# Reordering the first experts' stage, and four smaller edits, in a fused decoder, mixture and slot-attention kernel

## The edit

- Context statistics: the first two groups go ahead of the loop over pairs, and each later one stands between the gating product and the wait for the down projection. The scaling of group p stands behind the Silu of pair p.
- The output bias times the keep mask is added to `X` by GpSimd, two passes per group of 512 elements, where VectorE had four small instructions.
- Both choices work on the exponentials: the largest is 1 by construction, so its reduction and the division of all of them go; the sum and its reciprocal (first experts) follow after the choice is announced.
- No barrier stands ahead of the last experts; TensorE, VectorE and ScalarE wait for the counters that they need.
- The output is stored in eight DMAs, each when its group is complete.

```diff
 def pool_rest(pool, own):
-            prime(pool, "a_rstd")
-            steps(pool, own, [(lambda n, u: ln_rstd(pool, own, "a", 0, n, n, u, True), 0)], 8)
+            prime(pool, "a_rstd", "x_biased")
+            def bias_x(n, u):
+                own(pool.tensor_tensor(tile4(3, u), beside(ROW["b_out"]), bc(group_of(keep, n), C), ALU.mult))
+                pool.tensor_tensor(group(X, n), group(X, n), tile4(3, u), ALU.add).then_inc(S("x_biased"), 1)
+            steps(pool, own, [(bias_x, 0), (lambda n, u: ln_rstd(pool, own, "a", 0, n, n, u, True), 1)], 10)
...
 def route(dve, own, e, ...):
             own(dve.tensor_reduce(ra, L, AX_X, ALU.max))
-            tt(pr_, L, bc(ra, e), ALU.subtract).then_inc(S("route_shifted"), 1)
-            dve.wait_ge(S("route_exp"), 1 if pos else 2)
-            own(dve.tensor_reduce(rb, pr_, AX_X, ALU.add))
-            own(dve.reciprocal(rc, rb))
-            own(tt(pr_, pr_, bc(rc, e), ALU.mult))
-            for m, i, oh, src in ((m1, i1, h1_, pr_), (m2, i2, h2_, t_)):
-                own(dve.tensor_reduce(m, src, AX_X, ALU.max))
-                own(tt(oh, src, bc(m, e), ALU.is_equal))
-                own(tt(oh, oh, idx, ALU.mult))
-                own(dve.tensor_reduce(i, oh, AX_X, ALU.min))
-                own(tt(oh, idx, bc(i, e), ALU.is_equal))
-                if m is m1:
-                    own(stt(t_, oh, -4.0, pr_, ALU.mult, ALU.add))
+            tt(ex, L, bc(ra, e), ALU.subtract).then_inc(S("route_shifted"), 1)
+            dve.wait_ge(S("route_exp"), turn)
+            own(stt(h1_, ex, 1.0, idx, ALU.is_equal, ALU.mult))
+            own(dve.tensor_reduce(i1, h1_, AX_X, ALU.min))
+            own(tt(h1_, idx, bc(i1, e), ALU.is_equal))
+            own(stt(t_, h1_, -4.0, ex, ALU.mult, ALU.add))
+            own(dve.tensor_reduce(m2, t_, AX_X, ALU.max))
+            own(tt(h2_, t_, bc(m2, e), ALU.is_equal))
+            own(tt(h2_, h2_, idx, ALU.mult))
+            own(dve.tensor_reduce(i2, h2_, AX_X, ALU.min))
+            own(tt(h2_, idx, bc(i2, e), ALU.is_equal))
...
 def dve_rest(dve, own):
             def add_output(n, u):
-                for q in range(TPG):
-                    j = n * TPG + q
-                    own.do(stt(one(X, j), ROW["b_out"], keep[:, ds(j, 1)], one(X, j), ALU.mult, ALU.add))
-                own.sync()
+                after(dve, "x_biased", n)
                 after(dve, "y", n)
...
             dve.nop().then_inc(S("picked"), 1)
+            own(dve.tensor_reduce(rd, pb, AX_X, ALU.add))
+            own(dve.reciprocal(m1, rd))
+            own.do(tt(m2, m2, m1, ALU.mult))
...
+            dve.wait_ge(s_ctxk, 16)
+            ctx_stats(0)
+            ctx_stats(1)
             for p in range(E0 // 2):
...
                 tt(ring[1][u][:], ring[0][u][:], bank[2 + u][:], ALU.mult).then_inc(S("gated"), 1)
+                if p + 2 < NG:
+                    ctx_stats(p + 2)
                 dve.wait_ge(S("down"), 2 * p + 1)
                 dve.tensor_copy(OT[:, 2 * p], ...).then_inc(S("out_even"), 1)
-                if p == 0:
-                    dve.wait_ge(s_ctxk, 16)
-                (bn_stats and bn_aggr of context group p)
...
             route(dve, own, E1, ...)
...
-            phase_end(dve, 7)
+            after(dve, "zT_high_kept", NG - 1)
+            after(dve, "zT_kept", NG - 1)
             prime(dve, "y_added")
             prime(dve, "prod", lead=2 * FC)
...
 def act_rest(act, own):
             for p in range(E0 // 2):
-                if p:
-                    scale_ctx(p - 1)
                 act.wait_ge(S("gate"), p + 1)
...
                 act.activation(ring[0][u][:], bank[u][:], ACT.Silu).then_inc(S("silu"), 1)
+                scale_ctx(p)
                 act.wait_ge(S("down"), 2 * p + 2)
                 act.activation(OT[:, 2 * p + 1], ...).then_inc(S("out_odd"), 1)
-            scale_ctx(NG - 1)
...
 def pe_rest(pe, own):
-            phase_end(pe, 7)
+            after(pe, "updated_kept", ITERS * NG - 1)
+            after(pe, "gelu", ITERS * NG - 1)
+            after(pe, "z_zT", nth(ITEMS, "KAMF") - 1)
+            for name in ("zT_high_kept", "zT_kept", "w_high_kept", "w_low_kept"):
+                after(pe, name, NG - 1)
...
 def _(sp):
-            sp.wait_ge(s_phase, 4 * (LAST - 1))
-            sp.dma_start(out, X[:]).then_inc(s_out, 16)
-            sp.wait_ge(s_out, 16)
+            for n in range(NG):
+                js = slice(n * TPG, (n + 1) * TPG)
+                sp.wait_ge(S("y_added"), 2 + (n + 1) * E1)
+                sp.dma_start(out[:, js], X[:, js]).then_inc(s_out, 16)
+            sp.wait_ge(s_out, 16 * NG)
```

More of the change, by code:

```diff
@@ L280, in program @@
         block = ctx.enter_context(nc.Block())
-        LAST = 8
+        LAST = 7
         KINDS = "K" * NG + "N" * NG + ("A" * NG + "M" * NG) * ITERS + "F" * NG
@@ L330, in steps, with group_of @@
                 step(n)
+        def group_of(col, n):
+            return col[:, ds(n * TPG, TPG)]
         def group(buf, n):
@@ L533, in pool_rest, with route @@
             phase_end(pool, 7)
[L534 to L543, removed]
+        def route(dve, own, e, turn):
+            tt, stt = dve.tensor_tensor, dve.scalar_tensor_tensor
+            L, ex, h1_, h2_, t_ = (b[:, :, 0:e] for b in (lg, pb, oh1, oh2, tmpE))
             idx = iotaE[:, 0:e].unsqueeze(1).to_broadcast([P, NT, e])
             own(dve.tensor_reduce(ra, L, AX_X, ALU.max))
-            tt(pr_, L, bc(ra, e), ALU.subtract).then_inc(S("route_shifted"), 1)
-            dve.wait_ge(S("route_exp"), 1 if pos else 2)
-            own(dve.tensor_reduce(rb, pr_, AX_X, ALU.add))
-            own(dve.reciprocal(rc, rb))
-            own(tt(pr_, pr_, bc(rc, e), ALU.mult))
-            for m, i, oh, src in ((m1, i1, h1_, pr_), (m2, i2, h2_, t_)):
-                own(dve.tensor_reduce(m, src, AX_X, ALU.max))
-                own(tt(oh, src, bc(m, e), ALU.is_equal))
-                own(tt(oh, oh, idx, ALU.mult))
-                own(dve.tensor_reduce(i, oh, AX_X, ALU.min))
-                own(tt(oh, idx, bc(i, e), ALU.is_equal))
-                if m is m1:
-                    own(stt(t_, oh, -4.0, pr_, ALU.mult, ALU.add))
+            tt(ex, L, bc(ra, e), ALU.subtract).then_inc(S("route_shifted"), 1)
[9 more added lines that the diff above has]
+            own(tt(h2_, idx, bc(i2, e), ALU.is_equal))
         def dve_rest(dve, own):
@@ L580, in keep_logits @@
                     .then_inc(S("logits_kept"), 1)
-            steps(dve, own, [(add_output, 0), (lambda n, u: keep_logits(n, n, u, E0), 2)], 24)
+            steps(dve, own, [(add_output, 0), (lambda n, u: keep_logits(n, n, u, E0), 2)], 16)
             phase_end(dve, 3)
-            route(dve, own, E0, True)
+            route(dve, own, E0, 1)
             dve.nop().then_inc(S("picked"), 1)
+            own(dve.tensor_reduce(rd, pb, AX_X, ALU.add))
+            own(dve.reciprocal(m1, rd))
+            own.do(tt(m2, m2, m1, ALU.mult))
             dve.wait_ge(S("folded"), 2)
@@ L623, in dve_rest, with ctx_stats @@
             phase_end(dve, 5)
+            def ctx_stats(n):
+                u = n % 2
+                for q in range(TPG):
+                    own.do(dve.bn_stats(bnx[:, u * TPG + q], ctxk[:, n * TPG + q]))
+                own.sync()
+                for q in range(TPG):
+                    last = dve.bn_aggr(mvx[:, n * TPG + q], bnx[:, u * TPG + q])
+                last.then_inc(S("ctx_stats"), 1)
+            dve.wait_ge(s_ctxk, 16)
+            ctx_stats(0)
+            ctx_stats(1)
             for p in range(E0 // 2):
@@ L749, in dve_rest @@
             dve.wait_ge(S("logits_kept"), 2 + 2 * NG)
[L750 to L754, removed]
+            route(dve, own, E1, 2)
+            own(tsc(ra, m2, 1.0, None, ALU.add))
+            own(dve.reciprocal(m1, ra))
+            own(tt(m2, m2, m1, ALU.mult))
             own.do(tt(oh1[:, :, 0:E1], oh1[:, :, 0:E1], bc(m1, E1), ALU.mult))
@@ L786, in dve_rest @@
                 own.end(NG, E1 * TPG)
-            phase_end(dve, 8)
+            phase_end(dve, 7)
         def act_rest(act, own):
@@ L957, in act_rest @@
             act.preload_act_table(ACT.Silu)
-            phase_end(act, 7)
+            after(act, "router", 2 * NG - 1)
+            after(act, "zT_kept", NG - 1)
             prime(act, "ffn_silu")
@@ L968, in act_rest @@
                         act.activation(ring[f][e % 2][:], bank[f][:], ACT.Silu).then_inc(S("ffn_silu"), 1)
-            phase_end(act, 8)
+            phase_end(act, 7)
         def pe_rest(pe, own):
@@ L1196, in pe_rest @@
                 down(n, E1 - 1)
-            phase_end(pe, 8)
+            phase_end(pe, 7)
         @block.sync
```

## The program it belongs to

```python
x = x + decoder(ln(x), cond, ctx)          # 64 recurrent steps, output bias b_out where not stopped
x = x + ffn0(ln(x))                        # 16 experts, top 2 by softmax, 8 places per expert and batch
x = x + slots(cond, ctx_normed, ln(x))     # 3 rounds of slot attention
x = x + ffn1(ln(x))                        # 8 experts of 256 hidden, top 2, weights made to sum to 1

# ffn0, its experts:
gate_probs = softmax(x @ w_router);  top_k_probs, ei = top_k(gate_probs, 2)
h = silu(einsum(xin, w_gate)) * einsum(xin, w_fc);  o = einsum(h, w_proj)
y = sum(top_k_probs * o[ei, pos])
# ffn1:
scores = softmax(x @ router_w.T);  w, idx = top_k(scores, 2);  w = w / sum(w)
out = sum over e of cw[:, e] * (silu(x @ wg[e].T) * (x @ wu[e].T)) @ wd[e].T
# slots takes layernorm(ctx), which here is computed beside the first experts
```

## The kernel as it stood

| what | value |
|---|---|
| median of three runs | 1292.93 us (1292.37 to 1293.51) |
| the profiled execution, its own time | 1292.31 us |
| its span | 1290.4 us |
| mean granted TensorE clock | 0.724 |
| busy: TensorE, VectorE, ScalarE, GpSimd | 79%, 63%, 43%, 44% |
| first experts' stage | from 575.9 to 642.5 us of the span |
| last experts' products | from 989.7 us |

### One profiled run, no edit

How to read it: one execution, slowest core, us unless ns; L and a number is a source line. 1 busy time by engine, 2 the same in 40 slices (tenths; PEclk the granted TensorE clock), 3 DMA queues, 4 the chain that set the end, 5 groups by cost and what they waited for, 6 DMA issues and landing times.

```text
span 1290.4 us, 32747 instructions
## 1 busy us (share of the span) xinstructions
PE 1018.2 (79%) x10207; PEld 804.8 (62%) x10207; DVE 817.6 (63%) x3173; ACT 557.6 (43%) x1662; POOL 569.8 (44%) x1124
## 2 busy tenths in 40 slices
PE   2799999999999886665475376666756999999997
PEld 1777777677777666541054254545445888888886
DVE  7655555555555547673388898999984555555554
ACT  5533333333333334352355687878864222222221
POOL 4199877777777614101116848485792000000000
PEclk9855555555555556557688587787866999999999
DMA  4000000000000000100030000000000000000001
GB/s 171 1 1 0 0 0 0 0 0 0 0 0 0 0 25 25 65 1 0 13 151 1 1 2 1 2 1 2 1 1 1 1 0 0 0 0 0 0 0 65
DMA packets 2869, 17.12 MB, mean 13 GB/s; under 512 B 896, under 2 KB 1024, under 8 KB 1920
## 3 DMA queue, kind: packets, MB, share of 16 engines
q1 hardware_dynamic: 2816, 16.52, 3.3%
HBM read 14.42 MB, written 2.10 MB: 13 GB/s over the span
## 4 chain that ended last, share of the span: by engine, by line
PE 26%; DVE 12%; POOL 8%; issue 3%; ACT 1%; DVEq 0%; POOLq 0%; ACTq 0%
PE bank L1183 14%; PE bank L1176 9%; DVE bn L428 2%; DVE R L720 2%; POOL rs L441 2%; POOL rs L512 1%; POOL ring L521 1%; DVE mv L432 1%; DVE ring L708 1%; POOL nm L439 1%; POOL ve L440 1%; PE bank L1107 1%; DVE attn_top L697 1%; DVE ring L685 1%; POOL ve L511 0%
## 5 line engine op out<-in xcount | busy, mean ns | idle before, releaser
L1183 PE MATMUL bank<-zT_high_,weights_halves 128*128 x512 | 165.0, 404 | 11.0 <-ACTq L305 11.0
L968 ACT ACTIVATE ring<-bank 128x512 f32<-128x512 f32 x128 | 76.6, 599 | 220.3 <-PE bank L1183 220.3
L1626 PE MATMUL bank<-awb,W1B 128*128 128x4 f16 x4096 | 150.2, 167 | 0.5 <-DVE awb L1492 0.5
L1626 PEld LDWEIGHTS bank<-awb,W1B 128*128 128x128 f16 x4096 | 131.1, 105 | 24.3 <-issue 21.7
L1567 ACT ACTIVATE h<-bank,b_h 128x32 f32<-128x32 f32 x128 | 36.7, 287 | 232.9 <-PE bank L1641 232.9
L782 DVE TENSOR_TENSOR ring<-ring,bank 128x512 f32<-128x512 f32 x128 | 88.1, 688 | 72.4 <-ACT ring L968 37.9
L1176 PEld LDWEIGHTS bank<-W1B,ring 128*128 128x128 f32 x1024 | 122.9, 192 | 4.3
L1176 PE MATMUL bank<-W1B,ring 128*128 128x128 f32 x1024 | 123.3, 275 | 0.0
L1495 DVE TENSOR_REDUCE nmax<-bank 32x1 f32<-32x64 f32 x128 | 27.2, 212 | 133.9 <-PE bank L1647 133.9
L770 DVE SCALAR_TENSOR_TENSOR X<-bank,R,X 128x128 f32 x256 | 72.1, 344 | 62.1 <-PE bank L1176 62.1
L1183 PEld LDWEIGHTS bank<-zT_high_,weights_halves 128*128 128x128 f32 x512 | 92.9, 190 | 28.0 <-issue 11.1
(11 more groups left out here) (348 smaller groups left out, 2401.3 us busy)
## 6 DMA issues: line engine op xcount, KB each, us to landing
X<-x_dram SPq DMA_DIRECT2D x4, 512.0 KB, 5.9
R<-ctxT_dram SPq DMA_DIRECT2D x1, 2048.0 KB, 12.8
R<-ctx_tok_dram SPq DMA_DIRECT2D x1, 2048.0 KB, 8.0
R<-condb_dram SPq DMA_DIRECT2D x1, 2048.0 KB, 8.8
W1B<-wgu_dram SPq DMA_DIRECT2D x1, 2048.0 KB, 13.3
out_dram<-X SPq DMA_DIRECT2D x1, 2048.0 KB, 6.3
W1B<-wgf_dram SPq DMA_DIRECT2D x1, 1024.0 KB, 5.3
W1B<-wdn_dram SPq DMA_DIRECT2D x1, 1024.0 KB, 15.2
```

What stands on the lines that cost most here:

```text
L968: act.activation(ring[f][e % 2][:], bank[f][:], ACT.Silu).then_inc(S("ffn_silu"), 1)
L1183: last = mm(ps, wgu2[w_][:, e, at:at + P], zT2[z_][:, ds(n * 512, 512)], start=(i == 0), stop=(i == 2))
L1626: last = mm(psC[g][:, 4 * p:4 * p + 4], EWp[i][:, g * (BG // 2) + p, :], awb[g][:, 2 * p:2 * p + 2, :].rearrange("p b k -> p (b k)"), star ...
```

## On the chip

Change in run time: -3.6%.

| what | before | after |
|---|---|---|
| median | 1292.65 us (1291.1 to 1293.51) | 1246.18 us (1244.54 to 1246.91) |
| ratio | | 0.964, 95% interval 0.9623 to 0.9657 |
| profiled execution: its time, its span | 1292.31 us, 1290.4 us | 1244.54 us, 1242.8 us |
| busy: TensorE, VectorE, ScalarE, GpSimd | 79%, 63%, 43%, 44% | 81%, 65%, 45%, 47% |
| first experts' stage, granted clock in it | 66.6 us, 0.68 | 29.8 us, 0.90 |

What follows compares the result with a forecast made beforehand. The prediction took four stretches bound by chains of waits across engines, and the store, as what the change acts on. Its terms, -35 - 3 - 5 - 3 + 3 = -43, led from 1292.9 to 1250 us, range 1240 to 1263.

Steps and rivals of the forecast that it cites:

- First experts: First experts' stage: seven turns shorten from 8.0 to 3.3 us and the closing scaling leaves the end, -35 us.
- closing scaling: End of the first experts' stage: the last context scaling, about 2.7 us, leaves the end; counted within the -35 us.
- The clock: First experts' stage: dense TensorE work keeps the higher clock; at the lower clock a turn is about 5, gain -24.
- First choice of experts: First choice: five vector passes of 0.69 us each leave it, -3 us.
- Output bias moved to GpSimd: Bias stage: two GpSimd passes of 1.31 us ahead of rstd work, near 5.4 us a group against 5.25, +3 us.
- VectorE's saved passes: Bias stage: the passes VectorE no longer makes were not on that loop.
- Last choice and last experts: Last choice into last experts: the barrier goes, but the first up projection waits for primes behind the choice, -5 us.
- the idle time that would go: TensorE's idle time around the last choice: of 11.01 us about 5 go.
- The forward product: Last experts: only the first gate product moves forward once the barrier goes, within the -5 us.
- Store in eight parts: Output store: seven of eight groups leave early, the last 256 KB lands in about 3 us instead of 6.3, -3 us.

## Review

### Why the prediction came out right

The forecast was 1250 us, within 1240 to 1263; 1246.18 was measured. It was added up from one term for each edit; the terms measured below are lengths of the stages in one trace before and one after.

**First experts: -35 us forecast, -36.8 measured in the trace.** This is the main cause. Given the new order of this stage and nothing else, the kernel before took 1256.31 us instead of 1292.51. In the old order, VectorE made the statistics of a context group behind the down projection and bank copy of its own pair; the root on GpSimd, the scaling on ScalarE, and the next Silu and gating stood one behind another after that. The chain in the trace before, behind the bank copy of the seventh pair (629.79 to 630.48 us):

```profile
630.40 0.86 DVE L638 BATCH_NORM_STATS2 bnx<-R 128x6 f32<-128x128 f32 x4
...
632.07 1.04 POOL L482 TENSOR_TENSOR rsx<-sdx,mhalf 128x4 f32<-128x4 f32 x1
...
634.33 0.57 ACT L872 ACTIVATE ring<-bank 128x512 f32<-128x512 f32 x1
```

The scaling stands between the last two. The forecast had turns going from 8.0 to 3.3 us and a closing scaling of 2.7 us leaving the end; in the traces the seven turns went from 7.73 us on average to 3.12, which is 32.3 us, and the end lost 4.1, as the last statistics and root left it too. The first products, 0.4 us shorter, make up the rest. Of the two moves, the statistics carry the gain: put back behind the copy in the kernel after, they cost 40.5 us (1286.72 us), while the scaling alone put back ahead of the Silu cost 7.7 us (1253.92 us), its turn being 1.15 us longer.

**The clock.** The forecast expected a denser TensorE to keep the higher clock, and it did: the stage's granted clock went from 0.68 to 0.90, and the same 96 records took 26.3 us where they took 37.6. The Trainium skill (TensorE: Matmul & The Clock Gate, "What's actually happening") holds that the throttled state is the default and activity releases it; the traces agree, with these clocks. The clock is not the cause by itself. With the old order and each gate and fc product done twice, the clock was 0.83 and a turn 7.1 us, some 4 us less over the seven turns, which the doubled first products took back: the kernel took 1292.89 us, no gain at the end. But the new order needs the clock for its full gain: with before's products at the lower clock, a 2.08 us down projection and 3.46 us of gate and fc products, a turn would be near 5.5 us, and some 16 of the 36.8 us would be missing. That is an estimate; the new order at the lower clock was not run.

**First choice of experts, with five vector passes fewer: -3 forecast, -2.5 measured.** VectorE finished its passes 3.3 us earlier relative to its start (11.9 to 8.6 us), but TensorE's counting product began only 2.3 us earlier (12.0 to 9.7): it now stood behind a folded-weight product that waited for ScalarE.

**Output bias moved to GpSimd: +3 forecast, -0.4 measured, the wrong sign.** The step that failed is the price of GpSimd's two passes, taken as 1.31 us each and 5.4 us a group with the rstd work, above the stage's pace of 5.25. The multiply of two broadcast operands took 1.04 us and the add 1.27, so a group came to 5.2 us, the pace that the stage already had. With the bias back on VectorE the kernel took 1244.09 us, the same ratio to before within the intervals (0.9638 against 0.964, with some 2.8 us open either way), and two groups took 10.35 us instead of 10.42. That VectorE's saved passes were not on the loop, as the forecast had it, agrees with this.

**Last choice and last experts, without the barrier between them: -5 forecast, -2.7 measured.** The mechanism was right: only the first gate product moved ahead; TensorE made one product and then idled 3.31 us for the primes (initial credits of counters) that stand behind VectorE's choice. The mis-sized term is the idle time that would go, about 5 us of 11. TensorE's work without gaps began 7.85 us after the choice's first pass instead of 10.75, which is 2.9 us. The forward product brought nothing on top: before, eight products ran in the 7.2 us ahead of the first down projection, after it seven in 7.35 us, since the higher clock came about 5.2 us after that work began instead of 3.6. With the primes moved ahead of the choice the kernel took 1241.43 us, about 3.5 us less than the change by ratio, and its first down projection came 4.2 us earlier in the trace: the barrier's removal was worth about this much more than the change takes.

**Store in eight parts: -3 forecast, -4.6 measured** for the tail behind the last vector instruction: a part of 256 KB lands in 2.0 us (the median of the eight) where 2 MB took 6.3, and no engine drain stands ahead of the issue (0.1 us after the last addition instead of 0.3).

The two misses of the small terms (bias -3.4, last experts +2.3) partly cancel; the first experts (-1.8) and the store (-1.6) make most of the 4 us by which the forecast was high. That the total came so close is in part luck.

### What to carry to other kernels

When side work rides on a pipelined loop, look for the step of it that needs nothing of the loop but stands behind one of its waits: making it a turn or two ahead of its use took this loop from 7.7 us to 3.1 us a turn with the same instructions, part of it by the higher clock that came with the denser work. Removing a barrier pays only as far as the first counter behind it, so initial credits belong ahead of long work, not behind it. A busier engine's idle gaps show whether moved work fits: two GpSimd passes a group, 2.3 us, fitted gaps of 1.7 and 3.5 us in turn and left the pace of the groups as it was, and VectorE's freed 1.14 us a group gained nothing.

### What the runs showed of the hardware

A GpSimd multiply of two broadcast operands over 128 x 512 fp32 took 1.04 us, and an add of two dense ones 1.27 us, where VectorE's two-input pass of that shape took 0.69 us. The Trainium skill (GPSIMD Engine Reference, "Engine selection") puts two-input work on GpSimd at about twice VectorE's time; the add agrees at 1.84 times, the broadcast multiply is cheaper at 1.5. Operation and operands both differ, so no run here tells which of them makes it cheaper.

The time from the start of steady matmuls to the higher clock was not the same in three traces of the last experts' stage: about 3.6 us in the kernel before (idle 11.0 us ahead), 5.2 us in the kernel after, behind one early product and a gap of 3.3 us, and 5 us with the primes moved ahead of the choice (idle 3.4 us). In these traces, one each, an early product bought no earlier rise.
